# Moving half of the output stores to SyncE's DMA queue and the score operand loads to ScalarE's

### What is the reference?

```python
xn = _layernorm(x)
q = einsum('bse,edh->bsdh', xn, Wq) + bq      # 128 x 32 per token
k = einsum('bse,edh->bsdh', xn, Wk) + bk      # 8 heads, each repeated 4 times
v = einsum('bse,edh->bsdh', xn, Wv) + bv
scores = einsum('bsdh,bseh->bsde', q, k) / sqrt(128)
attn = softmax(scores, axis=-1)
out = einsum('bsde,bseh->bsdh', attn, v).reshape(b, s, 4096)
ffn = einsum('bsd,od->bso', xn, weight) + bias + where(use_lora, lora(xn), 0)
return x + out + ffn
```

### What does the change do?

In the last stage, the store of each tile's first half moves from GpSimd's to SyncE's queue, with a semaphore of its own (`OD`) for which the reuse of `xasm` now waits too. The loads of `qst` and `kst` move from SyncE's to ScalarE's queue: the first two chunks ahead of the loop, and chunk cki+2 after the 8 exponentials of chunk cki. Transfers and computation are the same.

```diff
--- before.py
+++ after.py
@@ -679,7 +679,7 @@
             return 32 * (tt // 3 + 1)
 
         def od_mark(tt):
-            return 32 * (tt // 3 + 1)
+            return 16 * (tt // 3 + 1)
 
         with ExitStack() as p5ctx:
             def p5sb(n_, s_):
@@ -698,42 +698,42 @@
             b_ps = [p5ctx.enter_context(nc.psum_tensor(f"b_ps{i}", [P, 16], F32)) for i in range(2)]
             scr5 = scr_d.rearrange("(t cc d) -> cc t d", t=TPC, cc=16)
 
+            def qk_load(eng, cki):
+                t0 = (cki // 4) * P + (cki % 4) * 32
+                eng.dma_start(out=qst[cki % 2][:].rearrange("j (t d) -> j t d", t=32),
+                              in_=scr5[0:8, t0:t0 + 32, :]).then_inc(QK[cki % 2].h, 16)
+                eng.dma_start(out=kst[cki % 2][:].rearrange("j (t d) -> j t d", t=32),
+                              in_=scr5[8:16, t0:t0 + 32, :]).then_inc(QK[cki % 2].h, 16)
+                QK[cki % 2].n += 32
+
             @block.sync
             def _(sy):
-                sy.wait_ge(BO[0].h, 8 * 16)
-                sy.wait_ge(BO[1].h, 8 * 16)
                 sy.wait_ge(SCA.h, p4_sca_end)
                 if taps:
                     sy.wait_ge(SQ.h, tap_xnT_sq)
 
-
-                for cki in range(4 * NT):
-                    if cki >= 2:
-                        sy.wait_ge(TEN.h, ten_schunk(cki - 2))
-                    t0 = (cki // 4) * P + (cki % 4) * 32
-                    sy.dma_start(out=qst[cki % 2][:].rearrange("j (t d) -> j t d", t=32),
-                                 in_=scr5[0:8, t0:t0 + 32, :]).then_inc(QK[cki % 2].h, 16)
-                    sy.dma_start(out=kst[cki % 2][:].rearrange("j (t d) -> j t d", t=32),
-                                 in_=scr5[8:16, t0:t0 + 32, :]).then_inc(QK[cki % 2].h, 16)
-                    QK[cki % 2].n += 32
-
+                def emit_out(tt):
+                    sy.wait_ge(VEC.h, vmark_half0[tt])
+                    sy.dma_start(
+                        out=out_d[tt * P: tt * P + 64, :]
+                        .rearrange("t (d h) -> d t h", h=32),
+                        in_=xasm[tt % 3][:, 0:2048]
+                        .rearrange("d (t h) -> d t h", h=32)).then_inc(OD[tt % 3].h, 16)
+                    OD[tt % 3].n += 16
+
+                for tt in range(NT):
+                    emit_out(tt)
 
             @block.gpsimd
             def _(g):
                 def emit_out1(ttE):
-                    g.wait_ge(VEC.h, vmark_half0[ttE])
-                    g.dma_start(
-                        out=out_d[ttE * P: ttE * P + 64, :]
-                        .rearrange("t (d h) -> d t h", h=32),
-                        in_=xasm[ttE % 3][:, 0:2048]
-                        .rearrange("d (t h) -> d t h", h=32)).then_inc(OG[ttE % 3].h, 16)
                     g.wait_ge(VEC.h, vmark_tile[ttE])
                     g.dma_start(
                         out=out_d[ttE * P + 64:(ttE + 1) * P, :]
                         .rearrange("t (d h) -> d t h", h=32),
                         in_=xasm[ttE % 3][:, 2048:4096]
                         .rearrange("d (t h) -> d t h", h=32)).then_inc(OG[ttE % 3].h, 16)
-                    OG[ttE % 3].n += 32
+                    OG[ttE % 3].n += 16
 
                 if taps:
                     g.wait_ge(SQ.h, tap_xnT_sq)
@@ -741,6 +741,7 @@
                     if tt == 1:
                         g.wait_ge(SCA.h, p4_sca_end)
                     if tt >= 3:
+                        g.wait_ge(OD[tt % 3].h, od_mark(tt - 3))
                         g.wait_ge(OG[tt % 3].h, od_mark(tt - 3))
                     for hf in range(2):
                         g.dma_start(
@@ -799,6 +800,12 @@
 
             @block.scalar
             def _(s):
+                s.wait_ge(BO[0].h, 8 * 16)
+                s.wait_ge(BO[1].h, 8 * 16)
+                if taps:
+                    s.wait_ge(SQ.h, tap_xnT_sq)
+                qk_load(s, 0)
+                qk_load(s, 1)
                 for tt in range(NT):
                     for ck in range(4):
                         cki = tt * 4 + ck
@@ -810,6 +817,8 @@
                             s.activation(ebf[cki % 2][:, g * 512:(g + 1) * 512],
                                          s_ps[gidx % 2][:], AF.Exp).then_inc(SCA.h, 1)
                             SCA.n += 1
+                        if cki + 2 < 4 * NT:
+                            qk_load(s, cki + 2)
             p5_sca_end = SCA.n
 
             @block.vector
```

### Where does the old version spend its time?

How to read it: one execution, slowest core, us unless ns; L and a number is a source line. 1 busy time by engine, 2 the same in 40 slices (tenths; PEclk the granted TensorE clock), 3 DMA queues, 4 the chain that set the end, 5 groups by cost and what they waited for, 6 DMA issues and landing times.

```text
span 1744.2 us, 20257 instructions; the slowest of 8 cores (1729.3 to 1744.2 us)
## 1 busy us (share of the span) xinstructions
PE 1389.5 (80%) x8705; PEld 690.1 (40%) x8705; DVE 260.9 (15%) x260; ACT 498.6 (29%) x496; POOL 287.0 (16%) x143
## 2 busy tenths in 40 slices
PE   0227899999999999999699999999996788545300
PEld 0113344444444444444344444444443666334200
DVE  6892200000000000000000000000000455322320
ACT  2552101111011133333433333333333565333100
POOL 6431111111111111111011111111111211211221
PEclk9999999999999999999699999999998555555555
DMA  9413887778887777887457777777777666666556
GB/s 224 151 60 30 80 79 73 73 73 78 81 82 74 73 73 75 82 81 77 97 52 74 73 74 72 75 73 75 73 71 97 91 93 92 87 90 91 82 84 85
DMA packets 376982, 144.76 MB, mean 83 GB/s; under 512 B 367600, under 2 KB 367632, under 8 KB 375824
## 3 DMA queue, kind: packets, MB, share of 16 engines
q0 software_dynamic: 342208, 118.31, 63.2%
q1 hardware_dynamic: 34688, 25.17, 6.2%
HBM read 207.20 MB, written 20.97 MB: 131 GB/s over the span
## 4 chain that ended last, share of the span: by engine, by line
PE 65%; issue 17%; DMA 7%; POOL 4%; DVE 4%; ACT 1%; POOLq 0%; DVEq 0%; ACTq 0%; SPq 0%
PE qk_ps L426 37%; PE f_ps L610 26%; DMA out<-xasm 2%; DMA out<-xasm_e 2%; POOL xasm L746 2%; DVE lnst L227 1%; POOL out L725 1%; DMA wsl<-wall 1%; DMA qkscr<-tsb 1%; DVE lnst L216 1%; PE f_ps L615 1%; DVE lnst L212 1%; PE xa_ps L441 1%; POOL xasm_e L746 1%; DVE lnst L220 1%
## 5 line engine op out<-in xcount | busy, mean ns | idle before, releaser
L426 PE MATMUL qk_ps<-xnT,wsl 128*128 128x512 bf16 x3072 | 667.4, 380 | 6.7 <-DMA wsl<-wall 5.7
L610 PE MATMUL f_ps<-xnT,wsl 128*128 128x512 bf16 x2048 | 450.5, 381 | 1.1 <-ACT tsb L550 1.1
L426 PEld LDWEIGHTS qk_ps<-xnT,wsl 128*128 128x128 bf16 x3072 | 301.3, 98 | 372.2 <-issue 12.7
L610 PEld LDWEIGHTS f_ps<-xnT,wsl 128*128 128x128 bf16 x2048 | 198.4, 98 | 250.9 <-issue 18.4
L642 ACT ACTIVATE ffno<-f_ps,fb_sb 128x512 f16<-128x512 f32 x64 | 152.5, 2629 | 299.0 <-PE f_ps L615 298.9
L822 DVE RECIPROCAL rdb<-b_ps 128x16 f32<-128x16 f32 x64 | 16.1, 252 | 1242.1 <-PE b_ps L791 1242.1
L810 ACT ACTIVATE ebf<-s_ps 128x512 bf16<-128x512 f32 x256 | 140.1, 596 | 161.6 <-PE s_ps L771 161.0
L771 PE MATMUL s_ps<-qst,kst 8*128 8x128 bf16 x1024 | 136.2, 298 | 52.6 <-ACT ebf L810 38.8
L379 POOL DMA_DIRECT2D wsl<-wall x46 | 77.2, 1679 | 590.9 <-PE qk_ps L426 577.9
L465 ACT ACTIVATE qsks<-qk_ps,bqss 128x512 bf16<-128x512 f32 x16 | 36.8, 2534 | 374.7 <-PE qk_ps L426 374.7
L593 POOL DMA_DIRECT2D wsl<-wall x32 | 53.6, 1676 | 457.9 <-PE f_ps L615 433.6
(11 more groups left out here) (72 smaller groups left out, 486.1 us busy)
## 6 DMA issues: line engine op xcount, KB each, us to landing
wsl<-wall POOLq DMA_DIRECT2D x80, 1024.0 KB, 10.1
xt<-x_in SPq DMA_DIRECT2D x8, 2048.0 KB, 10.4
xasm<-x_in POOLq DMA_DIRECT2D x10, 1024.0 KB, 13.3
out<-xasm POOLq DMA_DIRECT2D x10, 1024.0 KB, 12.4
xasm_e<-x_in POOLq DMA_DIRECT2D x6, 1024.0 KB, 13.5
out<-xasm_e POOLq DMA_DIRECT2D x6, 1024.0 KB, 13.6
qkscr<-tsb SPq DMA_DIRECT2D x16, 256.0 KB, 2.6
qst<-qkscr SPq DMA_DIRECT2D x32, 64.0 KB
```

What stands on the lines that cost most here:

```text
L426: mm = t.matmul(qk_ps[bank + half][:], wsl[ft % 2][:, c * P:(c + 1) * P], xnT[:, c * TPC + half * 512: c * TPC + (half + 1) * 512], start= ...
L610: t.matmul(f_ps[bank + half][:], wsl[ft % 2][:, c * P:(c + 1) * P], xnT[:, c * TPC + half * 512: c * TPC + (half + 1) * 512], start=(c == ...
```

### How fast was the old version?

| | before |
|---|---|
| median of 3 runs | 1746.75 us (1746.43 to 1747.0) |
| the profiled execution, its own time | 1745.83 us |
| span of its slowest core, core 3 | 1744.2 us (the cores: 1729.3 to 1744.2) |
| PE busy | 1389.5 us, 80% |
| ACT busy | 498.6 us, 29% |
| DVE busy | 260.9 us, 15% |
| POOL busy | 287.0 us, 16% |
| DMA queue q0 (software, GpSimd) | 118.31 MB, 63.2% of 16 engines |
| DMA queue q1 (hardware) | 25.17 MB, 6.2% of 16 engines |

### Faster or slower?

The edit saved 4.3% of the run time.

| | before | after |
|---|---|---|
| median | 1746.87 us | 1670.84 us |
| ratio, with its 95% interval | | 0.9568 (0.9553 to 0.9583) |
| profiled execution, its own time | 1745.83 us | 1675.89 us |
| span of its slowest core | 1744.2 us (core 3) | 1674.2 us (core 0) |
| POOL instructions | 143 | 135 |

A forecast was written before the change was run, and what follows sets the result against it. GpSimd's queue bounds the kernel before, the DMA engines after: 106 us saved, 50 us given back, leaves 56 us off 1747 us, so 1690 us; cases from 1645 to 1795 us. Faster 0.80, within 0.2% 0.05, slower 0.15.

The forecast's parts named there:

- GpSimd's queue, and not the computation, sets the pace: Last stage before the change: four transfer starts span 53.2 us a tile, while ScalarE would need only 28.6 us.
- The full worth of the eight transfers: GpSimd's queue, last stage: eight transfers fewer at 13.3 us each give 106 us if nothing else moved.
- What the added store gives back: SyncE's store, last stage: 128-byte rows at 34 ns take 17.5 us of all engines, giving back 50 us overall.
- So the engines become the limit: DMA engines, last stage: a tile asks 43.5 us of them, more than the 39.9 us of three GpSimd transfers.
- The case that was named for cheap rows: Store in the last stage: with rows under 34 ns GpSimd's queue stays the limit, time going toward 1645 us.
- A round of 48 us: One tile of the last stage after the change: about 48 us, with the DMA engines nine tenths busy.
- some 55: One tile of the last stage before the change: taken to last some 55 us.
- Eight tiles with 7 us each: Last stage: a tile falls from some 55 to about 48 us, so eight tiles give 56 us back.
- The rivals: Last stage: stored rows at 70 ns stall ScalarE, a tile takes some 61 us, kernel near 1795 us; slower 0.15.
- 4 were forecast: ScalarE's queue, last stage: the 64 moved operand loads cost it about 4 us a tile, inside its slack.

### Why was the prediction right, and which term was off?

The prediction was 1690 us, against 1747 us before; the kernel took 1671 us.

**The cause.** The last stage is paced by the number of 1 MB transfers that GpSimd's queue starts one after another. The change takes eight of thirty off it, and that is the whole gain. With the operand loads moved alone the kernel stayed at 1743 us (ratio 0.9985, 0.9968 to 1.0002); with the first half's store moved alone it took 1670.5 us, the time of the whole change (there by another limit, the operand loads that queue behind the store); with the change and the second half's store moved as well it fell to 1619 us. That GpSimd's queue, and not the computation, sets the pace before was forecast, and holds.

**The full worth of the eight transfers: 106 us forecast.** With SyncE's store left out altogether, so that GpSimd's queue has 22 transfers and nothing takes the place of the other eight, the kernel took 1644 us, 103 us less by the ratio (0.9412 of 1746 us). Right.

**What the added store gives back: 50 us forecast, 27 us measured.** This is the step that failed. The prediction took a stored row of 128 bytes at 34 ns of a DMA engine, from packets that were loads of 256-byte rows. The trace after has 15.9 ns for it, so one store costs 8192 x 15.9 / 16 = 8.1 us of all engines, not 17.5. "So the engines become the limit" was wrong with it for a tile as a whole: a tile asks 3 x 7.2 + 8.1 + 4.9 for the operands = 35 us of the DMA engines, less than the 39.9 us forecast for three starts, and their share in the stage was 0.78. GpSimd's queue stayed the limit, only stretched: its steps went from 13.6 us to 15.4 us in the mean. Without that store they are 13.8 us. The stretch sits in the eight steps beside a store of SyncE's, 17.8 us each against 13.9 us for the rest, and there the engines are crowded: a share of 0.89 to 1.11 in the 16 us behind each store, 0.54 to 0.70 between them. The forecast looked at the average over a tile, where the engines have room; the store's cost arises in the third of the time in which it runs.

**The case that was named for cheap rows.** The prediction said that with rows under 34 ns GpSimd's queue stays the limit and the time goes toward 1645 us. The rows were cheap and the queue stayed the limit, but the time was 1671 us, since this case had no price for the steps beside a store. The 1690 us lie 19 us above the result, the 1645 us 26 us below: that the sum came so near is in part luck, one price too high and one missing.

**A round of 48 us forecast.** From the load at 1412.56 us to the one at 1608.90 us the changed kernel needs 49.1 us for a tile, against 55.5 us before (1422.30 to 1644.48 us). The number was close, for a wrong reason: three steps, one of them stretched, and the wait for GpSimd's own store to land, not engines that are nine tenths busy all the time. The prediction's "some 55" before is the mean of four rounds; the one round whose starts it lists took 53.2 us.

**Eight tiles with 7 us each.** The gain isn't spread so. By the timelines of the two profiled executions, 70 us apart in span:

| stretch | before | after | gain |
|---|---|---|---|
| up to the first load of tile 3 | 1422.3 us | 1412.6 us | 9.7 us |
| four rounds, to the first load of tile 7 | 222.2 us | 196.3 us | 25.9 us |
| from there to the end of the span | 99.7 us | 65.3 us | 34.4 us |

In the four rounds half of what four transfers are worth (54 us) is given back. Behind the last loads, three transfers of 12.7 us leave the queue, and nearly all of it is kept. The prediction, which multiplied one tile's gain by eight, missed this. Over all eight cores of the two executions the three gains are 11, 30 and 35 us in the mean. The cores of the changed kernel differ more than before: 45.3 to 49.1 us a round, against 54.6 to 55.5 us, and the slowest one makes the time; why they differ isn't shown.

**The rivals.** A stored row didn't cost 70 ns but 15.9. ScalarE's exponentials took 140 us in the stage as before. Its starts of the operand loads took 0.27 and 0.39 us, 2.6 us a tile where 4 were forecast, and moving these loads alone changed nothing. TensorE's waits for operands did grow, from 13.5 to 38.6 us, but on the slowest core of the changed kernel the chain of waits that ends last doesn't pass through them. With the loads left behind the store on SyncE's queue the waits were 68.6 us, and the chain did pass through them.

What stays open is how SyncE's traffic holds up GpSimd's transfers: in the crowded DMA engines, or in the writing and handing over of GpSimd's descriptors (the entries that tell an engine what to move). The shares near 1 beside the stores point to the engines. GpSimd's stores from `xasm` took 15.9 us to land instead of 12.4, but their packets took no longer: 417 ns in the mean of all its packets, against 422 ns before. The Trainium skill ("DMA: Bandwidth & Descriptors", section "Queues, rings and completion order") says that a DMA engine takes turns between queues a packet at a time. The longer landings agree with that in direction only. By the packet times of the trace, as an estimate, each of the 17 packets that a GpSimd transfer has on an engine (6072 / 22 / 16) would wait for one of 15.9 and one of 38 ns, under 1 us in all. The landings grew by 3.5 us, so this alone doesn't account for them, and no run here isolates it.

### What carries over to other kernels?

When one queue issues megabyte transfers of short rows back to back, count its transfers and the step between their starts; each transfer that moves to another queue gives back its step, less what its traffic adds to those that stay. Look for that price in the microseconds in which the moved transfer runs, not in the average: here the engines had room over a tile and were crowded beside the store. Price the traffic by packets of the same direction and row size: a load of 256-byte rows was a bad measure for a store of 128-byte rows, by a factor of two. And look at the drain (the last stores, when nothing is left to load) by itself, since a transfer saved there was worth nearly its whole step, and one saved in the middle about half of it here. Last, an equal time isn't an equal cause: the store moved alone took the time of the whole change, with its chain of waits elsewhere.

### What did the runs show of the hardware?

- A transfer of 8192 rows of 128 bytes is landed as fast by a hardware queue as by GpSimd's: 16.7 us on SyncE's queue, 15.9 us on GpSimd's beside it, though the first needs 8192 single packets (15.9 ns each) and the second packs its rows (6072 packets for 23.37 MB, 3.9 KB each). Starting it cost SyncE's queue 0.37 us.
- A written row of 128 bytes took 15.9 ns of a DMA engine, a loaded row of 256 bytes, spread over 8 partitions, 38 ns. I had taken them for the same. Which of the differences (size, direction, partitions) makes the factor wasn't tried.
- The share of the DMA engines isn't bounded by 1: with both stores on SyncE's queue it was 1.09 over 50 us. Packet times can overlap, so a share near 1 says crowded, and one of 0.94 doesn't say that 6% are free.
- With nothing else running, GpSimd's step between two starts wasn't set by how full the DMA engines are: it was 12.7 us at the end of the kernel before, with nothing but stores left and the computation over, and the engines stood idle between the transfers (line below: busy tenths in 40 slices from 1680 us to the end). The Trainium skill ("DMA: Bandwidth & Descriptors", section "SWDGE vs HWDGE vs iDMA") has the descriptors of such a transfer computed by GpSimd's own cores; a fixed step agrees with that, and no run here measures that work by itself.

```profile
DMA  0049998200699982007999820089997100899961
```
